# Order of the top layers on TensorE in the head of a recommendation tower

**Profile.** The page is one execution under the profiler, slowest core; times in us unless marked ns, Lnnn a source line. Parts: engine busy times, 40 slices in busy tenths (PEclk is TensorE's granted clock), DMA queues, the critical chain, the costliest instruction groups (busy, mean ns, idle before and its releaser), DMA issues.

```text
span 2722.1 us, 36188 instructions
## 1 busy us (share of the span) xinstructions
PE 2648.0 (97%) x13648; PEld 2168.7 (80%) x13648; DVE 1945.2 (71%) x2523; ACT 1192.0 (44%) x1636; POOL 241.8 (9%) x363
## 2 busy tenths in 40 slices
PE   8999999999999999999999999999998999999897
PEld 6887888887788888888888888888776888888675
DVE  6687978889998878887555455555332798999643
ACT  3453345425653356324444443434333445445453
POOL 3160001011000111111000000000000111110000
PEclk9999999999999999999999999999999999999999
DMA  9667656376546767765321112224765344434310
GB/s 360 221 210 263 247 193 229 127 264 244 196 159 243 277 217 252 262 232 182 94 63 38 31 54 62 62 77 120 219 199 195 109 131 135 137 116 139 110 53 31
DMA packets 193942, 445.84 MB, mean 164 GB/s; under 512 B 18834, under 2 KB 82338, under 8 KB 193572
## 3 DMA queue, kind: packets, MB, share of 16 engines
q1 hardware_dynamic: 157860, 321.53, 35.3%
q0 software_dynamic: 35968, 122.79, 13.3%
HBM read 345.16 MB, written 99.09 MB: 163 GB/s over the span
## 4 chain that ended last, share of the span: by engine, by line
PE 65%; DVE 18%; issue 7%; ACT 4%; DMA 3%; SPq 2%; DVEq 0%; POOL 0%; ACTq 0%; POOLq 0%
PE enc_acc L654 12%; PE enc_acc L656 12%; PE enc_acc L655 12%; PE att_ps L1099 4%; PE att_ps L1101 4%; PE att_ps L1100 4%; PE att_ps L1113 2%; PE att_ps L1114 2%; PE att_ps L1115 2%; SPq L1232 2%; DVE int_dot L1856 2%; DVE enc_c_buf L535 2%; PE att_ps L1148 1%; PE att_ps L1133 1%; DVE int_dot L1859 1%
## 5 line engine op out<-in xcount | busy, mean ns | idle before, releaser
L654 PE MATMUL enc_acc<-enc_x_hi,enc_w_hi 128*128 128x512 f32 x1792 | 702.5, 392 | 21.2 <-DVE enc_x_lo L527 12.8
L655 PE MATMUL enc_acc<-enc_x_lo,enc_w_hi 128*128 128x512 f32 x1792 | 698.8, 390 | 0.0
L656 PE MATMUL enc_acc<-enc_x_hi,enc_w_lo 128*128 128x512 f32 x1792 | 698.8, 390 | 0.0
L654 PEld LDWEIGHTS enc_acc<-enc_x_hi,enc_w_hi 128*128 128x128 f32 x1792 | 337.3, 188 | 102.5 <-DVE enc_w_lo L520 13.6
L656 PEld LDWEIGHTS enc_acc<-enc_x_hi,enc_w_lo 128*128 128x128 f32 x1792 | 337.3, 188 | 70.7
L655 PEld LDWEIGHTS enc_acc<-enc_x_lo,enc_w_hi 128*128 128x128 f32 x1792 | 337.4, 188 | 69.2 <-issue 0.5
L406 ACT ACTIVATE enc_w_hi<-keep_carry 128x1024 fp32r<-128x1024 f32 x149 | 158.5, 1064 | 353.0 <-DVE keep_carry L503 266.8
L520 DVE TENSOR_TENSOR enc_w_lo<-keep_carry,enc_w_hi 128x1024 fp32r<-128x1024 f32 x149 | 181.8, 1220 | 88.6 <-ACT enc_w_hi L406 88.5
L1099 PE MATMUL att_ps<-att_s_parts,att_w_hi 128*128 128x512 f32 x512 | 202.1, 395 | 0.2
L1100 PE MATMUL att_ps<-att_s_parts,att_w_hi 128*128 128x512 f32 x512 | 199.4, 389 | 0.0
L1101 PE MATMUL att_ps<-att_s_parts,att_w_lo 128*128 128x512 f32 x512 | 199.3, 389 | 0.0
(11 more groups left out here) (255 smaller groups left out, 4861.3 us busy)
## 6 DMA issues: line engine op xcount, KB each, us to landing
keep_carry<-w_enc SPq DMA_DIRECT2D x256, 512.0 KB, 4.5
enc_w_more<-w_enc SPq DMA_DIRECT2D x128, 512.0 KB, 4.6
pre<-enc_c_buf POOLq DMA_DIRECT2D x24, 1024.0 KB, 5.9
enc_raw<-pre POOLq DMA_DIRECT2D x64, 256.0 KB, 6.3
mixed<-late_tiles SPq DMA_DIRECT2D x32, 512.0 KB, 3.1
attn<-out_out_st SPq DMA_DIRECT2D x16, 1024.0 KB, 5.3
keep_carry<-attn SPq DMA_DIRECT2D x32, 512.0 KB, 4.0
int_top<-top_x POOLq DMA_DIRECT2D x31, 512.0 KB, 4.7
```

The lines of the kernel that those rows point to most:

```text
L654: pe.matmul(acc[:, t, :], w_hi[:, s % RING, rows], x_hi[:, s % RING, :], start=k == 0, stop=False)
L655: pe.matmul(acc[:, t, :], w_hi[:, s % RING, rows], x_lo[:, s % RING, :], start=False, stop=False)
L656: last = pe.matmul(acc[:, t, :], w_lo[:, s % RING, rows], x_hi[:, s % RING, :], start=False, stop=k == KH - 1)
```

**Timings so far.**

| what | us |
|---|---|
| median of three executions | 2725.24 (2719.82 to 2726.61) |
| the profiled execution, its own time | 2723.99 |
| its span in the trace | 2722.1 |
| PE busy over the span | 2648.0 (97%) |
| second half's post layer: last matmul starts (PE) | 2664.47 |
| first half's first top layer: first and last matmul start (PE) | 2670.28 and 2682.36 |
| second half's z: VectorE splits the four tiles from | 2680.49, 2681.86, 2683.33, 2684.70 |
| second half's first top layer: first and last matmul start (PE) | 2698.64 and 2709.63 |
| ScalarE copies the second result out (`head_y`) from | 2719.98 |

**Computes.**

```python
amp = jnp.sqrt(mr ** 2 + mi ** 2)                       # measured amplitudes, (1024, 512)
z = gelu(_ln(amp @ post_W.T + post_b, post_g, post_be)) # post layer, layer norm, GELU
h = jnp.concatenate([z, r_x], axis=1)
h = jnp.maximum(h @ W_top1 + b_top1, 0.0)               # first top layer, 2560 -> 512
h = jnp.maximum(h @ W_top2 + b_top2, 0.0)               # second, 512 -> 256
y = h @ W_top3                                          # last, 256 -> 1
```

**Modification.** On TensorE the first top layers of both halves stand in a row, then both second layers, then both last ones; the first quarter (`kt` 0) of the first half's first layer stands between the post layer and the means. ScalarE's steps follow the same order. The second layers write banks 4, 5 and 6, 7, the last layers banks 0 and 1, `h2` has a tile for each half, and the second half's first layer no longer waits for `top2_out`.

```diff
-        h2 = m.sb("h2", [P, 2, HALF])
+        h2 = m.sb("h2", [P, 2, 2, HALF])
...
-        B_POST, B_MEAN, B_TOP1, B_TOP2, B_TOP3 = (4, 0), (0, 0), (4, 0), (2, 6), (4, 5)
+        B_POST, B_MEAN, B_TOP1, B_TOP2, B_TOP3 = (4, 0), (0, 0), (4, 0), (4, 6), (0, 1)
...
-            h1(0)
-            h2_out(0)
-            result(0)
-            h1(1)
-            h2_out(1)
-            result(1)
+            for step in (h1, h2_out, result):
+                step(0)
+                step(1)
...
-            def layer(hb, what, bank, tile, tiles, done):
+            def layer(hb, what, bank, tile, tiles, done, some=range(DK)):
...
-                for kt in range(DK):
+                for kt in some:
...
-            def top_1(hb):
+            def top_1(hb, some=range(DK)):
                 pe.wait_ge(var, 4 * hb + 3)
                 pe.wait_ge(w_split, W_LOADS)
-                if hb:
-                    pe.wait_ge(top2_out, 2)
...
             post(1)
+            top_1(0, (0,))
             means(1)
-            top_1(0)
+            top_1(0, (1, 2, 3))
+            top_1(1)
             top_2(0)
+            top_2(1)
             top_3(0)
-            top_1(1)
-            top_2(1)
             top_3(1)
```

More of the change, by code:

```diff
@@ L2269, in h2_out @@
                     act.wait_ge(top2, 2 * hb + mt + 1)
-                    act.activation(h2[:, mt, :], ps[:, B_TOP2[hb] + mt, :], ACT.Relu,
+                    act.activation(h2[:, hb, mt, :], ps[:, B_TOP2[hb] + mt, :], ACT.Relu,
                                    bias=bias[:, 3, mt:mt + 1]).then_inc(top2_out, 1)
@@ L2457, in means @@
                               ).then_inc(col_mean, 1)
-            def top_1(hb):
+            def top_1(hb, some=range(DK)):
                 pe.wait_ge(var, 4 * hb + 3)
                 pe.wait_ge(w_split, W_LOADS)
-                if hb:
-                    pe.wait_ge(top2_out, 2)
-                layer(hb, Z, B_TOP1[hb], lambda kt, mt: (TOP1 + kt, slice(mt * P, (mt + 1) * P)), DK, top1)
+                layer(hb, Z, B_TOP1[hb], lambda kt, mt: (TOP1 + kt, slice(mt * P, (mt + 1) * P)), DK, top1, some)
             def top_2(hb):
@@ L2473, in top_3 @@
                 for mt in range(2):
-                    last = pe.matmul(ps[0:1, B_TOP3[hb], :], bias[:, 4, mt:mt + 1], h2[:, mt, :],
+                    last = pe.matmul(ps[0:1, B_TOP3[hb], :], bias[:, 4, mt:mt + 1], h2[:, hb, mt, :],
                                      start=mt == 0, stop=mt == 1)
```

**Forecast.** From 2664 us TensorE was taken as the chain, broken by waits for other engines. Gains of 2.8, 1.6, about 1, 4.3, 1.7, 2.3 and 0.8 us summed to 14.5, taken as 14: 2711 us, 2704.5 to 2718 in 8 of 10.

**After the run.** The kernel needs nearly the same time, 0.49% less.

| what | before | after |
|---|---|---|
| median, us (five executions each) | 2725.24 (2719.82 to 2729.45) | 2712.1 (2709.0 to 2713.8) |
| ratio, 95% interval | | 0.9951 [0.9939, 0.9963] |
| the profiled execution, its own time | 2723.99 | 2713.8 |
| its span in the trace | 2722.1 | 2711.9 |
| start of the post layer's last matmul, second half | 2664.47 | 2668.26 |

The kernel is faster by 13.1 us, 0.49%. The spans of the two traces differ by 10.2 us only, because the part of the program up to the end of the second half's post layer, which is the same in both, happened to end 3.8 us later in the trace after. So times of the head are compared from the start of the last matmul of the second half's post layer; by this ruler the gain is 14.0 us.

The account below looks back on a forecast made before the run.

Parts of the forecast that it names:

- The quarter fits into the wait ahead of the means: Before the means on TensorE: twelve matmuls moved ahead, 2.8 us, fit into the 3.1 us wait; 2.8 us gained.
- The means run at the full clock, which brings 1.6 us, and the slow start of the layer behind them goes, about 1 us: Second half's means and the layer behind: full clock brings z 1.6 us earlier; the slow start's end brings about 1 us.
- The forecast's own time for the end of that layer, near 2678: First half's first top layer: its remaining 36 matmuls should end near 2678.
- The 5.8 us wait becomes one of some 1.5 us, as z's first tile is split near 2679.7: Wait after the first half's first layer: shrinks from 5.8 to some 1.5 us, 4.3 us gained.
- About nine matmuls at low clock become full ones, 1.7 us: Matmuls behind the 5.8 us wait: 0.24 us each instead of 0.43 us, 1.7 us gained.
- The waits of 1.5 and twice 0.8 us vanish behind the other half's layers, 3.1 us: Before second half's second layer and both last layers: 2.3 us for 1.5 and first 0.8, then 0.8 us gained.
- The clock may fall in the new pause, and in the worst case stay low for 96 matmuls: First and second layers after the new pause: 0.19 us more per matmul, 18 us, ending at 2729; slower given 0.03.
- that low spells end within 4 us: Reason against the worst case: the low clock spells before the change ended within 4 us.
- The 0.5 us taken off for a loss of clock in the new pause: At the new 1.5 us pause: possible clock loss, for which the 14.5 us sum was taken as 14.

**Why the prediction was right, and which of its terms were off.**

The change makes the kernel 13.1 us faster, 2712.1 against 2725.24 us; 2711 had been forecast, with 2704.5 to 2718 as the range. The main cause is that TensorE runs the layers in a row over both halves, above all the two first top layers. Before, TensorE waited 5.8 us between the first half's first and second layer, because VectorE takes up the first half's sums only after it has split the second half's z (the input of its first top layer, made from the post layer's output by way of the means of the layer norm). In the trace before, TensorE starts the last matmul of that first layer at 2682.36, and VectorE still has this to do (start, length, engine, line, operation: the last split of z, the sums, the splits that the second layer needs):

```profile
2684.70 0.69 DVE L2327 TENSOR_TENSOR head_x_lo<-head_act_a,head_x_hi 128x512 fp32r<-128x512 f32 x1 [0.68 <-ACT head_x_hi L2260]
2685.30 2.48 DVE L2368 TENSOR_TENSOR head_amp<-head_ps,head_amp 128x512 f32<-128x512 f32 x4
2687.70 2.48 DVE L2371 SCALAR_TENSOR_TENSOR head_c_lo<-head_amp,head_c_hi 128x512 fp32r<-128x512 f32 x4
```

TensorE waited again for VectorE inside the second half. With the second half's first layer in the place of the long wait, VectorE's and ScalarE's work on one half lies behind TensorE's work on the other, and TensorE's waits in the head fall from 12.0 to 2.0 us.

From the start of the last matmul of the second half's post layer to the start of the last copy, the head took 55.5 us before and 41.5 with the whole change. With the row of layers alone, and the whole first layer of the first half behind the means instead of a quarter of it ahead of them, it took 44.0: 11.5 of 14.0 us. With the quarter alone, in the old order, it took 54.8. With the quarter and only the two first layers in a row, the second and last layers being left one half behind the other, it took 43.5: 12.0 of 14.0 us. By these differences the row of the two first layers alone is worth some 9.5 us, an estimate; it was not run by itself. The dropped wait for `top2_out` gains nothing of its own: before, the second half's first layer started at 2698.64, straight behind the first half's last layer (2696.83 and 1.88 us), and none of TensorE's waits stands there. Whether another order on VectorE would have removed the same wait was not run.

What was said step by step, with the stretches of the two traces, in us:

| stretch | before | after | gained | forecast |
|---|---|---|---|---|
| post layer's last matmul to the means (after, with twelve matmuls in it) | 3.47 | 3.47 | 0 | 0 |
| means to the last matmul of the first half's first layer | 14.42 | 9.96 | 4.46 | 2.8 + 1.6 + 1 |
| from there to the next layer | 6.17 | 2.05 | 4.12 | 4.3 |
| from there to the last copy | 31.45 | 26.05 | 5.40 | 1.7 + 2.3 + 0.8 |
| sum | 55.51 | 41.53 | 13.98 | 14.5, taken as 14 |

- *The quarter fits into the wait ahead of the means.* It does: the means start as far behind the post layer as before, 3.47 us, and 0.3 us of wait is left. Twelve matmuls at 0.233 us are 2.8 us.
- *The means run at the full clock, which brings 1.6 us, and the slow start of the layer behind them goes, about 1 us.* This is the term that was too large: both together brought 4.46 - 2.80 = 1.66 us in place of 2.6. Before, the first matmul of the layer starts at 2670.28, while the means, 3.34 us long, run on to 2671.27; so the same low clock was counted twice. The forecast's own time for the end of that layer, near 2678, did not have this error, and it was met: counted from the post layer as before, the layer's last matmul starts at 2677.90. From 2682.36 that is 4.5 us, not the 5.4 that went into the sum. The means took 1.97 us, and VectorE could take them up 1.4 us earlier (5.46 against 6.83 us behind the post layer), not 1.6.
- *The 5.8 us wait becomes one of some 1.5 us, as z's first tile is split near 2679.7.* The new wait is 1.7 us, and the step brought 4.1 us. Counted from the post layer, z's first tile is split 1.4 us earlier than before (14.64 against 16.02 us).
- *About nine matmuls at low clock become full ones, 1.7 us.* The first half's second layer takes 5.36 us from its first to its last start in place of 7.13: 1.8 us.
- *The waits of 1.5 and twice 0.8 us vanish behind the other half's layers, 3.1 us.* They do, and are worth 5.40 - 1.77 = 3.6 us; the 0.5 us above the listed waits is put down to the restart behind each, which no run separates. With the second and last layers of each half left one behind the other, the two waits of 0.8 us came back and the head took 2.0 us more.
- *The clock may fall in the new pause, and in the worst case stay low for 96 matmuls.* It did not fall: the granted clock is 1.00 in every stretch from 2655 us to the end. The reason given against this case, that low spells end within 4 us, is weaker than it looked: with the quarter alone in the old order, twelve matmuls in a row ran at the low clock, 5.3 us.

The steps add up to 14.5 us: 0.9 too much at the means and 0.2 at the 5.8 us wait, 0.6 too little at the waits that vanish. The 0.5 us taken off for a loss of clock in the new pause, which did not come, closed the rest. So the mechanism was right, but that the forecast of 14 us meets the measured 14.0 so closely is in part luck.

How much is the clock? The old order, with throwaway matmuls in the two long waits so that the clock stays at 1.00, took 52.5 us: 3.0 us of 14.0. The larger part is the waits themselves: TensorE's fell from 12.0 to 2.0 us. In the trace before, behind the wait of 5.8 us, the granted clock was 0.50 from 2688.5 to 2691.5 us; the matmuls start 0.427 us apart from the second to the ninth, and 0.233 from the tenth on. The Trainium skill, TensorE: Matmul & The Clock Gate, section "HAM oscillation — how this bites in real kernels", describes groups of matmuls that start at half rate behind each wait for a transfer, and a loop reordered so that TensorE stays at the full rate. The trace agrees with the slow start, here behind a wait for VectorE. The Trainium skill, on the same page, section "Wait — 56ns, not 53.3ns?", gives 426.7 and 215.7 ns from start to start for 512 columns at the two levels; the first agrees, for the second this trace has 0.233 us, and the measurement holds here.

The quarter shows how gains depend on what else is there: alone it brought 0.7 us, on top of the row of layers 2.5 (44.0 to 41.5). Alone, most of the time that it freed was waited away at the next point, 8.9 us in place of 5.8.

Whole times do not resolve steps of 2 us here: without the quarter the kernel took 2711.7 us, with it 2712.1, although the head is 2.5 us shorter with it. The mark just ahead of the change, the start of the post layer's last matmul, lay anywhere between 2660.95 and 2668.26 us in six traces, with the same program ahead of it.

**What to carry to other kernels.**

Where two independent halves go through the same chain of layers, run layer by layer over both halves, so that the other engines' work on one half lies behind TensorE's work on the other; look for waits between two layers of one half. Work moved into one wait brings only what the next wait on the chain does not take back, so follow it to the end before counting it. For an effect of some us in a kernel of thousands, measure in the trace from a mark just ahead of the change.

**What the runs showed of the hardware that was not expected.**

- The pause before the means was 3.08 us before and again with the row of layers without the quarter, but the means took 3.33 us in the one and 2.42 us in the other. In the first microsecond of the means the granted clock was 0.72 in the one and 1.00 in the other: it fell at a different point behind the same pause. From the means to the last matmul of the layer behind them it was 14.42 and 14.34 us, so the low spell had moved and cost the same.
- After a pause of 5.8 us the first half's second layer ran some nine matmuls at 0.43 us, after one of 8.9 us twelve. After pauses of 1.5 to 1.9 us the granted clock stayed at 1.00 in all five traces that have one.
